# Turning the layer inputs with transposing DMAs in place of TensorE transposes and VectorE copies

**Profile.** How to read it: one execution, slowest core, us unless ns; L and a number is a source line. 1 busy time by engine, 2 the same in 40 slices (tenths; PEclk the granted TensorE clock), 3 DMA queues, 4 the chain that set the end, 5 groups by cost and what they waited for, 6 DMA issues and landing times.

```text
span 2252.0 us, 32511 instructions; the slowest of 8 cores (2245.3 to 2252.0 us)
## 1 busy us (share of the span) xinstructions
PE 2144.9 (95%) x10828; PEld 1031.6 (46%) x10828; DVE 1323.3 (59%) x2097; ACT 816.9 (36%) x1016; POOL 358.3 (16%) x776
## 2 busy tenths in 40 slices
PE   4689999999999999999999999999999999999997
PEld 3455444444444444444444444444444444444443
DVE  7826784755647575564748466574747556473403
ACT  6777515042332515233241514324250423324230
POOL 1200212121111212121121202012121211111100
PEclk9889999999999999999999999999999999999999
DMA  8757314031321304132220413121140413122010
GB/s 253 225 178 227 120 38 141 29 135 44 109 70 59 120 29 140 42 109 76 91 79 29 150 38 119 60 103 66 49 139 29 141 38 113 66 73 69 38 56 38
DMA packets 57572, 209.82 MB, mean 93 GB/s; under 512 B 6296, under 2 KB 6462, under 8 KB 57152
## 3 DMA queue, kind: packets, MB, share of 16 engines
q1 hardware_dynamic: 57408, 207.74, 27.3%
HBM read 169.96 MB, written 37.75 MB: 92 GB/s over the span
## 4 chain that ended last, share of the span: by engine, by line
PE 72%; DVE 17%; issue 8%; ACT 2%; DVEq 1%; DMA 0%; POOL 0%; SPq 0%; ACTq 0%; POOLq 0%
PE pb L507 38%; PE pc L525 22%; PE pc L481 5%; PE pb L463 3%; DVE u L969 2%; PE pt L429 2%; PE pt L422 2%; DVE raw L917 2%; DVE raw L919 2%; DVE pool L1036 2%; DVE pool L1034 2%; DVE u L984 1%; DVE n2fm L900 1%; DVE xs L1021 1%; DVE u L963 1%
## 5 line engine op out<-in xcount | busy, mean ns | idle before, releaser
L507 PE MATMUL pb<-n2fm,w1r 128*128 128x512 bf16 x4096 | 905.8, 380 | 24.8 <-DVE n2fm L900 18.4
L525 PE MATMUL pc<-w2r,gel 128*128 128x512 fp8e4 x4096 | 914.9, 379 | 0.0
L507 PEld LDWEIGHTS pb<-n2fm,w1r 128*128 128x128 fp8e4 x4096 | 400.5, 98 | 509.4 <-issue 37.9
L525 PEld LDWEIGHTS pc<-w2r,gel 128*128 128x128 bf16 x4096 | 395.9, 98 | 456.3 <-issue 0.6
L740 ACT ACTIVATE gel<-pb,b1col,a1col 128x512 bf16<-128x512 f32 x512 | 397.0, 776 | 531.2 <-PE pb L507 530.9
L714 ACT ACTIVATE pool<-pool,rsn 128x1024 f32<-128x1024 f32 x128 | 157.9, 1234 | 707.4 <-POOL rsn L331 707.4
L326 POOL TENSOR_SCALAR te<-mv 128x1 f32<-128x1 f32 x256 | 77.9, 304 | 1795.0 <-DVE mv L923 1757.7
L329 POOL TENSOR_TENSOR rsn<-te,mhalf 128x1 f32<-128x1 f32 x256 | 186.8, 730 | 38.5 <-POOL te L326 1.2
L1034 DVE TENSOR_TENSOR pool<-pc,a2rep 128x1024 f32<-128x1024 f32 x64 | 78.1, 1220 | 167.6 <-PE pc L525 167.3
L1013 DVE TENSOR_TENSOR pool<-pc,n1tm 128x1024 f32<-128x1024 f32 x64 | 78.3, 1224 | 146.4 <-PE pc L481 145.8
L900 DVE COPY n1fm<-pt 128x1024 bf16<-128x1024 bf16 x60 | 41.5, 691 | 205.8 <-PE pt L422 205.7
(11 more groups left out here) (119 smaller groups left out, 1282.1 us busy)
## 6 DMA issues: line engine op xcount, KB each, us to landing
w1r<-scr_w SPq DMA_DIRECT2D x128, 512.0 KB, 3.3
xs<-x SPq DMA_DIRECT2D x64, 512.0 KB, 7.0
out<-xs SPq DMA_DIRECT2D x64, 512.0 KB, 2.7
xl<-x SPq DMA_DIRECT2D x60, 512.0 KB, 5.4
gel<-w SPq DMA_DIRECT2D x32, 512.0 KB, 6.9
wst<-w SPq DMA_DIRECT2D x24, 512.0 KB, 5.8
scr_w<-xs SPq DMA_DIRECT2D x8, 512.0 KB, 6.4
pool<-w SPq DMA_DIRECT2D x8, 512.0 KB, 5.1
```

The costliest lines, as they stand in the source:

```text
L507: mm = e.matmul(pb[hb % 2][:, :], w[:, k * 512 + hbq * 128:k * 512 + (hbq + 1) * 128], n2fm[:, k * T:(k + 1) * T], start=(k == 0), stop=(k ...
L525: mm = e.matmul(pcm[m % 2][:, ng * 512:(ng + 1) * 512], gel[:, hb * T + m * 128:hb * T + (m + 1) * 128], w2r[:, hb * H + ng * 512:hb * H + ...
```

**Timings so far.**

| what | value |
|---|---|
| time, median | 2254.1 us |
| profiled execution, its own time | 2253.53 us |
| span of its slowest core | 2252.0 us |
| TensorE matmul busy | 2144.9 us (95%) |
| VectorE busy | 1323.3 us (59%) |
| ScalarE busy | 816.9 us (36%) |
| DMA, hardware queue | 27.3% of 16 engines, 207.74 MB |

**Reference program.**

```python
def reference(x, ...):
    # layer 0 (sandwich); x is [16, 4096, 1024]
    x = x + _layernorm(ssm(_layernorm(x), ...))
    x = x + _layernorm(ffn(_layernorm(x), ...))
    return x

def ssm(x, ...):     # P = 256 states of two phases, a linear recurrence over the 4096 steps
    Bu = jnp.einsum('blh,pht->blpt', x, B_mat)
    ...
    _, xs = jax.lax.associative_scan(_binary_operator, (M_exp, F_mat), axis=1)
    ys = xs[..., steps.shape[0]:, :]
    Cy = jnp.einsum('blpt,hpt->blht', ys, C_mat)
    return Cy[..., 0] - Cy[..., 1] + x * D_vec

def ffn(x, w1, b1, w2, b2):      # 1024 -> 4096 -> 1024, weights as mean(|w|) * sign(w)
    h = jax.nn.gelu(jnp.einsum('bsd,hd->bsh', x, bw1) + b1, approximate=False)
    return jnp.einsum('bsh,dh->bsd', h, bw2) + b2
```

**Change tried.** The inputs of unit 0 are turned as before. For the units behind it, `turn1` and `turn3` issue a transposing DMA of one token tile (256 KB) from `n1tm` or `n2tm` to `n1fm` or `n2fm` from SyncE's queue; the calls of `t1`, `t3` and of VectorE's copies for these units go. The B product and FFN1 wait for the DMAs' semaphores, VectorE multiplies `n1tm` by D in place once all four tiles of a unit are turned, and ScalarE writes the next `n2tm` tile once the DMA has read the old one. The B groups of the steady units move from FFN2 steps 4 and 16 to 8 and 20 in the second token tile.

```diff
+            def turn1(w, i):
+                e.wait_ge(act_done, A_["ap", 1, w, i])
+                if i == 0:
+                    e.wait_ge(pe_done, E_["bu", w - 1, 3])
+                e.dma_start(out=n1fm.ap().rearrange("q (k j) -> q k j", k=8)[:, :, i * 128:(i + 1) * 128],
+                            in_=n1tm[:, i * H:(i + 1) * H], transpose=True).then_inc(d_t1, 16)
+
+            def turn3(v, m):
+                e.wait_ge(act_done, A_["ap", 2, v, m])
+                if m == 0:
+                    e.wait_ge(pe_done, E_["f1", v - 1, 31])
+                e.dma_start(out=n2fm.ap().rearrange("q (k j) -> q k j", k=8)[:, :, m * 128:(m + 1) * 128],
+                            in_=n2tm[m % 2][:, :], transpose=True).then_inc(d_t3[m % 2], 16)
...
@@ SyncE, prologue (unit 1)
+                if j in (37, 38, 42, 43) and NU > 1:
+                    turn1(1, (37, 38, 42, 43).index(j))
...
@@ SyncE, steady units
                 for p in range(8, 11):
                     load_w1(8 * u + p)
+                if w < NU:
+                    turn1(w, 0)
+                    turn1(w, 1)
+                if v < NU:
+                    turn3(v, 0)
+                    turn3(v, 1)
+                if w < NU:
+                    turn1(w, 2)
+                    turn1(w, 3)
+                if v < NU:
+                    turn3(v, 2)
                 store(u, 0)
                 if v < NU:
                     load_xs(v, 3)
+                    turn3(v, 3)
                 store(u, 1)
...
@@ TensorE, b_group
-                    e.wait_ge(dve_done, V_["evac", "t1", v, 3])
+                    e.wait_ge(d_t1, 64 * v)
...
@@ TensorE, ffn1
-                if hb == 0:
-                    e.wait_ge(dve_done, V_["evac", "t3", u, 3])
+                if hb == 0 and u == 0:
+                    e.wait_ge(dve_done, V_["evac", "t3", 0, 3])
+                elif hb == 0:
+                    e.wait_ge(d_t3[0], 32 * u)
+                    e.wait_ge(d_t3[1], 32 * u)
...
@@ TensorE, steady units
                         if w < NU:
-                            if m == 0 and hb in (4, 10, 16, 22):
-                                t1(w, (4, 10, 16, 22).index(hb))
-                            if m == 1 and hb in (4, 16):
-                                b_group(w, (4, 16).index(hb))
+                            if m == 1 and hb in (8, 20):
+                                b_group(w, (8, 20).index(hb))
                             if m == 2 and hb in (4, 16):
                                 b_group(w, 2 + (4, 16).index(hb))
-                        if v < NU:
-                            if m == 1 and hb == 24:
-                                t3(v, 0)
-                            if m == 2 and hb in (10, 24):
-                                t3(v, 1 + (10, 24).index(hb))
-                            if m == 3 and hb == 8:
-                                t3(v, 3)
...
@@ VectorE, dterm
-                e.wait_ge(pe_done, E_["t1", v, i])
+                if v == 0:
+                    e.wait_ge(pe_done, E_["t1", 0, i])
+                elif i == 0:
+                    e.wait_ge(d_t1, 64 * v)
...
@@ VectorE, steady units
-                    for i in range(4):
-                        n1fm_in(w, i)
-                        dterm(w, i)
                 ev(u, 0)
                 if w < NU:
+                    for i in range(4):
+                        dterm(w, i)
                     umul(w, 0)
                 out(u, 0)
...
                 if v < NU:
-                    n2fm_in(v, 0)
                     x1(v, 3)
```

More of the change, by code:

```diff
@@ L142, in build_program @@
         d_st = [sem(f"d_st{r}") for r in range(NSLOT)]
+        d_t1 = sem("d_t1")
+        d_t3 = [sem(f"d_t3{r}") for r in range(2)]
         E_, V_, A_, G_ = Tally(), Tally(), Tally(), Tally()
@@ L282, in sp_program @@
                 load_xl(2, 3)
+                turn1(2, 0)
+                turn1(2, 1)
+            if NU > 1:
+                turn3(1, 0)
+                turn3(1, 1)
+            if NU > 2:
+                turn1(2, 2)
+                turn1(2, 3)
+            if NU > 1:
+                turn3(1, 2)
             store(0, 0)
@@ L285, in sp_program @@
                 load_xs(1, 3)
+                turn3(1, 3)
             store(0, 1)
@@ L597, in pe_program @@
                 if NU > 1:
-                    if hb in (8, 9, 13, 14):
-                        t1(1, (8, 9, 13, 14).index(hb))
                     if hb in (15, 16, 18, 20):
@@ L615, in pe_program @@
                     if NU > 2:
-                        if m == 1 and hb in (4, 10, 20, 28):
-                            t1(2, (4, 10, 20, 28).index(hb))
                         if m == 2 and hb in (4, 16):
@@ L621, in pe_program @@
                             b_group(2, 2 + (0, 12).index(hb))
-                    if NU > 1:
-                        if m == 2 and hb in (10, 24):
-                            t3(1, (10, 24).index(hb))
-                        if m == 3 and hb in (6, 20):
-                            t3(1, 2 + (6, 20).index(hb))
             for u in range(1, NU):
@@ L723, in n2 @@
             def n2(v, m):
[L724 to L727, removed]
+                if m >= 2 and v >= 1:
+                    e.wait_ge(d_t3[m % 2], 32 * v - 16)
+                elif v >= 2:
+                    e.wait_ge(d_t3[m % 2], 32 * (v - 1))
+                elif m >= 2:
+                    e.wait_ge(pe_done, E_["t3", 0, m - 2])
+                elif v == 1:
+                    e.wait_ge(pe_done, E_["t3", 0, m + 2])
                 apply(2, v, m, n2tm[m % 2][:, :], slot(v, m))
@@ L935, in stats1 @@
                     stats(1, v, i, xl[k % 2])
-            def n1fm_in(v, i):
-                evac(n1fm.ap().rearrange("q (k j) -> q k j", k=8)[:, :, i * 128:(i + 1) * 128], "t1", v, i)
             def n2fm_in(v, m):
-                if m == 0 and v >= 1:
-                    e.wait_ge(pe_done, E_["f1", v - 1, 31])
                 evac(n2fm.ap().rearrange("q (k j) -> q k j", k=8)[:, :, m * 128:(m + 1) * 128], "t3", v, m)
             def dterm(v, i):
-                e.wait_ge(pe_done, E_["t1", v, i])
+                if v == 0:
+                    e.wait_ge(pe_done, E_["t1", 0, i])
+                elif i == 0:
+                    e.wait_ge(d_t1, 64 * v)
                 e.tensor_tensor(n1tm[:, i * H:(i + 1) * H], drep[:, :], n1tm[:, i * H:(i + 1) * H], M).then_inc(dve_done, 1)
@@ L1196, in dve_program @@
             if NU > 1:
-                n1fm_in(1, 0)
                 stats1(1, 2)
-                n1fm_in(1, 1)
             wabs(36)
@@ L1203, in dve_program @@
             wabs(38, 40)
-            if NU > 1:
-                n1fm_in(1, 2)
             wabs(42)
             if NU > 1:
-                n1fm_in(1, 3)
                 for i in range(4):
@@ L1268, in dve_program @@
             out(0, 0)
+            ev(0, 1)
             if NU > 2:
                 for i in range(4):
-                    n1fm_in(2, i)
                     dterm(2, i)
-            ev(0, 1)
             if NU > 2:
@@ L1276, in dve_program @@
             if NU > 1:
-                n2fm_in(1, 0)
                 x1(1, 3)
@@ L1282, in dve_program @@
                 tail(2, 0)
-            if NU > 1:
-                n2fm_in(1, 1)
             ev(0, 2)
@@ L1288, in dve_program @@
                 tail(2, 1)
-            if NU > 1:
-                n2fm_in(1, 2)
             if NU > 2:
@@ L1293, in dve_program @@
                 tail(2, 2)
-            if NU > 1:
-                n2fm_in(1, 3)
             if NU > 2:
@@ L1336, in dve_program @@
                 out(u, 1)
-                if v < NU:
-                    n2fm_in(v, 1)
                 if w < NU:
@@ L1342, in dve_program @@
                 ev(u, 2)
-                if v < NU:
-                    n2fm_in(v, 2)
                 if w < NU:
@@ L1347, in dve_program @@
                     carry(w)
-                if v < NU:
-                    n2fm_in(v, 3)
             ev(NU - 1, 3)
```

**Effect.** Faster: a run takes 3.3% less time than it did.

The changed kernel takes 2180.19 us (median) against 2254.03 us: ratio 0.9674, 95% interval 0.9652 to 0.9696, so 74 us or 3.3% faster.

A forecast was written before the change was run, and what follows sets the result against it. The prediction took TensorE to bound the kernel from 400 us to the end: 2254 - 53 (transposes) - 14 (wait before FFN1) = 2187, plus 3 us for DMAs, about 2190 us, range 2170 to 2300.

The forecast's parts named there:

- The groups of transposes leave TensorE's stream, 120 x 0.44 = 53 us: TensorE's stream: 60 groups of eight transposes for n1fm and 60 for n2fm go, at 0.44 us each, 53 us saved.
- FFN1's wait for VectorE's last copy goes, 14 of 18.4 us: Before the first FFN1 matmul: TensorE's wait for VectorE's last copy into n2fm goes, 14 us of 18.4 counted as saved.
- The transposing DMAs cost 3 us: SyncE's queue: eight 256 KB transposing DMAs per unit, six issued when FFN1 ends, just meet the B group's need; 3 us added.
- The way to the other side: 5 us a transpose, one behind the other, 2367 us: Six DMAs take 30 us, TensorE stands 13 us in some 14 units: 2367 us; slower by over 2% had chance 0.26.
- No gain in the prologue beyond its groups: Prologue with its sign and abs work: left as it is, no gain counted.
- VectorE's 83 us of copies, "which isn't on the path by itself": VectorE: 120 copies of 0.69 us go, not on the path by themselves, except the late copy before FFN1.

**Why the prediction was right, point by point.**

The main cause: TensorE bounds the kernel, and 120 groups of eight transposes left its stream, at 0.44 us each 53 us; with them went 18.4 us in which FFN1 waited for VectorE's last copy. That is 71 of the 74 us. As ScalarE's order stood, all of it could be had only because VectorE's copies went too (last point).

- *The groups of transposes leave TensorE's stream, 120 x 0.44 = 53 us.* Right. With 108 groups of idle transposes put back into the changed kernel it took 2230.0 us in place of 2180.2, 0.46 us a group. FFN2's stage fell from 67.1 to 62.2 us in a unit, the wait before FFN1 included.
- *FFN1's wait for VectorE's last copy goes, 14 of 18.4 us.* The mechanism was right, the size too small: all of it went. With only that copy moved ahead in the kernel before, and no DMA, the kernel took about 2235 us, 18 to 20 us less than before, and FFN1 started without the wait.
- *The transposing DMAs cost 3 us.* Nothing could be seen of it. The prediction had, at worst, the six transposes that are issued when FFN1 ends in single file at 3 us each, 18 us against the 17.3 us until the B product needs them. They overlap: issued in 9 us, each landed 3.1 to 4.4 us after its issue, and the last one that the B product needs was there some 5 us early. The 512 KB loads of w1r landed in 3.5 us in place of 3.3, medians of the whole kernel. The Trainium skill (DMA: Bandwidth & Descriptors, Rules for kernel authors) says that a transpose next to ordinary DMAs needs nothing, where two transposes from different queues have to be serialized; that is about the data and not about time, and no run here shows it.
- *The way to the other side: 5 us a transpose, one behind the other, 2367 us.* It didn't come: neither the 5 us nor the single file.
- *No gain in the prologue beyond its groups.* Perhaps 2 to 3 us were missed. FFN1 of the second unit starts at 312.5 in place of 321.1 us on the slowest cores, and 7.0 us sooner by the median of the cores; in one execution the cores lie 7 to 8 us apart there. Twelve groups of transposes ahead of it explain 12 x 0.44 = 5.3 us. Where the rest comes from wasn't tried.
- *VectorE's 83 us of copies, "which isn't on the path by itself".* True of the kernel before but for the 18.4 us: with only the last copy moved, TensorE no longer waited for VectorE there. But it is the step that nearly failed. With the transposes gone FFN2 is 4.9 us shorter, and VectorE, which works off the B groups and the output tiles in order, has no idle time left from the second B group to the fourth output tile: 36.8 us of work, which ends 1.3 us after FFN1's start. With 108 idle copies put back on VectorE, which nobody waited for, the changed kernel took 2217 us: VectorE came to the fourth tile 3.4 us after FFN1's start, the tile's normalization stood ahead of FFN1's fifth GELU in ScalarE's order, and FFN1 lost 2 to 4 us in each of 13 units. With that one ScalarE instruction moved three GELUs back, and the same copies, it took 2175.6 us. So the copies had to go too, as long as ScalarE's order stayed: with them the gain is 37 us and not 74. The sum didn't have that; on this point it came out right by luck, because the change takes out both.

The parts don't add up: putting back the slots alone costs 50 us, the copies alone 37 us, 87 together, where the change brought 74. With the DMAs for n1fm alone the kernel took 2241.4 us, a gain of 13 us: FFN1 then waited 27.9 us for VectorE's copies in place of 18.4, since TensorE was done with FFN2 sooner and VectorE was not.

The change also moves the first two B groups of a unit four steps, 1.7 us, later, and so takes that much from VectorE's tightest stretch; no run puts them back. By the rows they could have stayed, an estimate: 1.7 us earlier the first B group would still have come some 3 us after its last tile.

The prediction's 2190 us against 2180.2: 4.4 us of the wait and 3 us of DMA cost too cautious, and the 2 to 3 us of the prologue left out, all three to the same side.

**What to carry to other kernels.**

When work leaves the engine that bounds a stage, its slots come back at their price from start to next start, but every other engine then has that much less time in the stage: look for the chain with the least slack left, here VectorE's output tile and an in-order ScalarE stream behind it. A wait of 1.3 us per unit may come only from the order of two instructions, and go with no other change. And removed work, put back idle on one engine at a time, tells slots, load and order apart.

**What the runs showed of the hardware.**

A transposing DMA of 128 x 1024 bf16 from SBUF to SBUF landed in 3.1 to 4.4 us in a steady unit, and two that follow one another held SyncE's queue for 2.6 to 3.3 us, 1.2 to 1.3 us each as a rule, where a plain 512 KB copy that waited for nothing took it 0.3 to 0.5 us. The page's DMA lines of after, and a stretch of the steady unit in which only transposes were in flight (its last two numbers are the DMA engines' busy share and GB/s):

```profile
DMA packets 184283, 241.14 MB, mean 111 GB/s; under 512 B 133016, under 2 KB 133182, under 8 KB 183872
...
q1 hardware_dynamic: 184128, 239.21, 36.8%
...
1259.00:1262.00 3.00, 3.00 (x15) 1.37 (x14) 0.00 (x0) 0.00 (x0) 0.00 (x0) 1.00 1.00 188
```

Before, the queue had 57408 packets, 207.74 MB and 27.3%. The difference, 126720 packets and 31.5 MB for 120 transposes, is 1056 packets each, of 248 bytes on average. In engine time it is 0.368 x 2177.3 - 0.273 x 2252.0 = 186 us, an estimate of 169 GB/s, if the copies took as long as before; these moved at 207.74 MB / 615 us = 338 GB/s. The stretch by itself shows 188 GB/s with the engines busy throughout. So a transposed byte took nearly twice the DMA time of a copied one. The Trainium skill (Advanced Engine Details and Errata, X-Bar Transpose (TRN2)) has transposing DMAs as fast as regular ones, at 350 to 400 GB/s; this case shows about half of that, and for it the measurement decides. The destination here is a strided view, 128 columns out of every 512; no run has a contiguous one, so whether that is the reason stays open.
